# Fewer waits for weight loads, denominators without a transfer, and squares on VectorE in an eight-core transformer layer

## The chip, the cores and the metric

The kernel runs on the 8 cores of one Trainium2 chip. Each core has TensorE (matmuls, into the accumulators called PSUM), VectorE, ScalarE, GpSimd, and SyncE (SP), which mostly issues transfers; 16 DMA engines move the data between the memories. The metric is the time of the slowest core in microseconds (us), lower is better. Each core takes one half of the tokens of one of four sequences, in interleaved blocks of 128, so the cores exchange nothing.

## The reference

```
x = layernorm(x + attention(x))          # x: 4 sequences x 4096 tokens x 1024
x = layernorm(x + ffn(x))

attention: q = rms_norm(x Wq), 16 heads of 64, of which 32 channels enter the scores
           kv = x Wkv (128 wide); k = rms_norm(kv Wk); v = kv Wv (32 a head)
           probs = softmax(causal(q k^T / 8)); out = (probs v, padded to 64) Wo
ffn:       gate = silu(bitlinear(x, w_gate)); up = bitlinear(x, w_up)   # 1024 -> 4096
           out = bitlinear(gate * up, w_down)                           # 4096 -> 1024
bitlinear: weights rounded to -1, 0, 1 times a scale, activations to 8-bit steps
           by the largest value of their row
```

## The kernel before, in words

Instructions are not written straight to the engines. A small recorder (`Prog.emit`) collects for each engine a list of instructions with the semaphores each waits for and raises, and replays it. `cV`, `cA`, `cT` and `cG` are the counters of VectorE, ScalarE, TensorE and GpSimd; `cV.v` is their value at the moment of recording, so a wait for `(cV, cV.v)` is one for all VectorE work recorded so far. Every instruction of VectorE, ScalarE and GpSimd also waits for the one before it on its own engine (`set_auto`). Each engine works its list in order, SP and its transfers too.

Three stages follow one another.

*Stage 1* (to about 1430 us): GpSimd makes small constants (masks, selection matrices such as `ind4`) and then issues the first weight loads; keys, values and queries are projected, and in between the FFN's weights are quantized and stored to memory as `scr_g`, `scr_u` and `scr_d`.

*Stage 2* (attention): four rounds `tc` of 512 own tokens, in each four groups `gi` of four heads. A group runs over its blocks of 128 keys: four score matmuls (L697), one exponential over four heads (L716), on the diagonal a mask (L724), then matmuls with `dencol` into `ps_den` (sums of the probabilities; only rows 0, 32, 64 and 96 hold one, the others are zero, L741) and with the values into `ps_pv` (L757). At the group's end the four sums are copied (L782), moved by SP to a 4-partition tile `den4` (L784), clamped (L787), inverted (L789), split into two bf16 parts (L790, L791) and spread over the partitions by two matmuls with `ind4` (L793, L796); L799 copies the result and L802 multiplies. TensorE comes to the next group's scores only behind L796. After four groups, four blocks of 128 tokens are projected (L820) into the same accumulators `ps_den` and `ps_pv`; L831 and L835 add the input `xo_t` and sum, ScalarE squares and sums (L839), and a chain of small operations makes the layernorm, stored at L876.

*Stage 3* (FFN): `emit_xprep` loads 512 tokens (L946), quantizes them (L954 to L977) and has TensorE transpose them (L924, copied by L29 on VectorE and L30 on ScalarE). Then, for each of four rounds `tc`, eight blocks `io` of 512 inner channels: SP loads a gate and an up tile of 1 MB each (L1003, L1007) into one of two buffers, and for four token blocks eight gate matmuls (L1028) and eight up matmuls (L1034) run, ScalarE applies silu (L1042) and VectorE multiplies (L1048). Then the products are quantized and transposed (L1058 to L1078), the down-projection runs with its own weight loads (L1098, L1115), L1133 adds the input, the next round's tokens are prepared, and for each of four token blocks ScalarE squares (L1149) and the layernorm ends in a store (L1184), which SP issues ahead of the next round's weight loads.

Of the kernel before, what the change touches and what calls it, by code (L numbers as in the profile page):

```python
# [9 lines left out]
F32 = mybir.dt.float32  # L10
BF16 = mybir.dt.bfloat16
AF = mybir.ActivationFunctionType
ALU = mybir.AluOpType
# [8 lines left out]
D = 1024  # L22
# [67 lines left out]
def build_nc():  # L90
# [22 lines left out]
    P = Prog()  # L113
    t, v, s, g, y = "tensor", "vector", "scalar", "gpsimd", "sync"

    es = ExitStack()
    with es:
        sb = lambda name, shape, dt: es.enter_context(nc.sbuf_tensor(name, shape, dt))
# [5 lines left out]
        ind4 = sb("ind4", [4, 128], BF16)  # L124
# [3 lines left out]
        onesf = sb("onesf", [128, 128], F32)  # L128
        qg8 = sb("qg8", [128, 1], F32)
# [7 lines left out]
        sm = sb("sm", [128, 16], F32)  # L137
# [3 lines left out]
        cA = Ctr(es.enter_context(nc.semaphore("cA")))  # L141
        cV = Ctr(es.enter_context(nc.semaphore("cV")))
# [13 lines left out]
        with at:  # L156
# [9 lines left out]
            with s1:  # L166
# [24 lines left out]
                with ps1:  # L191
# [13 lines left out]
                                      incs=[(qSm, 16)])  # L205
                    _gprev = None
                    def _gchain(fn):
                        global _unused
                        nonlocal _gprev
                        _gprev = P.emit(g, fn, waits=([_gprev] if _gprev else []), incs=[(cG, 1)])  # L210
# [24 lines left out]
                    _gchain(lambda e: e.memset(qmax2[:], 0.0))  # L235
                    mk_const = _gprev
                    P.emit(v, lambda e: e.tensor_sub(maskD[:], maskD[:], mtmp[:]),
                           waits=[(qSm, mk_small[1]), (cG, mk_const[1])])
# [3 lines left out]
                           incs=[(cV, 1)])  # L242
                    P.emit(g, lambda e: e.dma_start(
                        out=wq_sb.rearrange("p (c n) -> p c n", c=8),
                        in_=dwq.rearrange("(c p) n -> p c n", p=128)), incs=[(qW, 16)], dma=True)
                    P.emit(g, lambda e: e.dma_start(
                        out=wkv_sb.rearrange("p (c n) -> p c n", c=8),
                        in_=dwkv.rearrange("(c p) n -> p c n", p=128)), incs=[(qW, 16)], dma=True)
                    P.emit(g, lambda e: e.dma_start(out=wk_sb[:], in_=dwk), incs=[(qW, 16)], dma=True)
                    mk_wload = P.emit(g, lambda e: e.dma_start(out=wv_sb[:], in_=dwv),  # L250
                                      incs=[(qW, 16)], dma=True)
# [104 lines left out]
                    for c5 in range((8 if STAGE > 2 else NB5) if STAGE >= 2 else 0):  # L356
# [4 lines left out]
                        w = [(qW, mk_wload[1])] if c5 == 0 else []  # L361
                        if c5 < 2:
                            w += [(qP[0], qP[0].v), (qP[1], qP[1].v)]
                        if mk_trdone[par5] is not None:
                            w.append(mk_trdone[par5])
                        mk_x = P.emit(g, lambda e, s0=s0, xst=xst: e.dma_start(
                            out=xst.rearrange("p (n f) -> p n f", n=4),
                            in_=dx[s0:s0 + 512, :].rearrange("(n p) f -> p n f", p=128)),
                            waits=w, incs=[(qX2[par5], 16)], dma=True)
# [12 lines left out]
                        for c in range(8):  # L382
                            w = [(cV, cV.v), (cA, cA.v)] if c == 0 else []
# [3 lines left out]
                                start=(c == 0), stop=(c == 7)), waits=w,  # L387
# [251 lines left out]
            with s2:  # L639
# [5 lines left out]
                den4 = b2("den4", [4, 512], F32)  # L645
                den4h = b2("den4h", [4, 512], BF16)
                den4l = b2("den4l", [4, 512], BF16)
# [7 lines left out]
                with ps2:  # L655
# [17 lines left out]
                    for tc in range(4 if STAGE >= 4 else 0):  # L673
# [3 lines left out]
                        mk_gd = None  # L677
                        mk_pvdone = None
                        for gi in range(4):
# [99 lines left out]
                            w = [mk_mmd]  # L779
                            if mk_gd is not None:  # L780
                                w.append((qD, mk_gd[1]))
                            mk_denevac = P.emit(v, lambda e: e.tensor_copy(  # L782
                                den_sb[:], ps_den[:]), waits=w, incs=[(cV, 1)])
                            mk_gd = P.emit(y, lambda e: e.dma_start(  # L784
                                out=den4[:], in_=den_sb[::32, :]),
                                waits=[mk_denevac], incs=[(qD, 16)])
                            P.emit(v, lambda e: e.tensor_scalar_max(  # L787
                                den4[:], den4[:], 1e-30), waits=[(qD, mk_gd[1])])
                            P.emit(v, lambda e: e.reciprocal(den4[:], den4[:]))  # L789
                            P.emit(v, lambda e: e.tensor_copy(den4h[:], den4[:]))  # L790
                            mk_hl = P.emit(v, lambda e: e.tensor_sub(  # L791
                                den4l[:], den4[:], den4h[:]), incs=[(cV, 1)])
                            P.emit(t, lambda e: e.matmul(  # L793
                                ps_bc2[:], ind4[:], den4h[:], start=True, stop=False),
                                waits=[(cV, mk_hl[1])])
                            mk_bc = P.emit(t, lambda e: e.matmul(  # L796
                                ps_bc2[:], ind4[:], den4l[:], start=False, stop=True),
# [8 lines left out]
                        for i4 in range(4):  # L806
# [5 lines left out]
                            for fh in range(2):  # L812
# [26 lines left out]
                            mk_sq = P.emit(s, lambda e: e.activation(  # L839
                                xo_t[:], r_t[:], AF.Square, accum_out=sm[:, 2:3]),  # L840
                                waits=[(cV, mk_r[1])], incs=[(cA, 1)])
                            P.emit(v, lambda e: e.tensor_add(
                                sm[:, 0:1], sm[:, 0:1], sm[:, 1:2]),
                                waits=[(cA, mk_sq[1])])
# [35 lines left out]
                        mk_denevac = (cV, cV.v)  # L880
                        mk_pvdone = (cV, cV.v)
# [5 lines left out]
        with s3:  # L887
# [21 lines left out]
            with ps3:  # L909
# [87 lines left out]
                for tc in range(4 if STAGE >= 5 else 0):  # L997
                    for io in range(8):
                        bi = io % 2
                        w = [(cV, cV.v)]  # L1000
# [147 lines left out]
                    for i4 in range(4):  # L1148
                        mk_sq = P.emit(s, lambda e, i4=i4: e.activation(  # L1149
                            hbuf[:, 0:D], r2f[:, i4 * D:(i4 + 1) * D], AF.Square,  # L1150
                            accum_out=sm[:, 2:3]), waits=[(cV, cV.v)], incs=[(cA, 1)])
                        P.emit(v, lambda e, i4=i4: e.tensor_add(
                            sm[:, 0:1], xsc2[:, 2 * i4:2 * i4 + 1],
                            xsc2[:, 2 * i4 + 1:2 * i4 + 2]), waits=[(cA, mk_sq[1])])
# [91 lines left out]
```

How the kernel before makes its waits and increments, by code:

```python
            def run(e):  # L74
                for fn, waits, incs in ops:
                    for h, v in waits:
                        e.wait_ge(h, v)
                    if fn is None:
                        assert not incs, "fn=None cannot carry incs"
                        continue
                    inst = fn(e)
                    for h, n in incs:
                        inst.then_inc(h, n)
```

## Time and profile before

| | |
|---|---|
| median of 3 runs | 4452.4 us (4446.27 to 4453.85) |
| the profiled execution: time, span of its slowest core | 4450.28 us, 4448.8 us |
| spans of the 8 cores | 4428.3 to 4448.8 us |
| busy: TensorE, weight loads, VectorE, ScalarE, GpSimd | 1733.0, 595.7, 1381.3, 930.2, 17.7 us |
| chain that ended last: TensorE, ScalarE, VectorE, DMA | 22%, 14%, 13%, 12% of the span |
| attention from, FFN from, end of the span | about 1430, 2652, 4449 us |

The profile is that of core 7. Busy times are averages over stages whose limits differ, so no engine looks full; which wait ends last in a stage has to be read from the waits and the timeline. The granted clock is TensorE's, as a share of 2.4 GHz, and is met at 1.0 and at 0.5 (1.2 GHz); a value between is a mean over time.

### The profile page before, as it was taken

To read this page: it belongs to the slowest core of one execution; us is meant where nothing else is said; L and a number is where in the kernel's file an instruction comes from. 1 tells how busy PE (TensorE), PEld (TensorE's weight loads), DVE (VectorE), ACT (ScalarE), POOL (GpSimd) and SP (SyncE) were. 2 spreads that over 40 slices of the span, in tenths; PEclk is the share of its full clock that TensorE was granted. 3 is DMA by queue.
4 is the path that set the end of the run, shared out by engine and by line. 5 is a ranking of instruction groups with operands and counts; after the bars stand their busy time and mean duration, and the time that the engine had idled before them with its cause. 6 is when DMAs were issued, how large, how long until landed. Compare 5 with 4: busy or idle time off the path is not lost.

```text
span 4448.8 us, 29544 instructions; the slowest of 8 cores (4428.3 to 4448.8 us)
## 1 busy us (share of the span) xinstructions
PE 1733.0 (39%) x8824; PEld 595.7 (13%) x8824; DVE 1381.3 (31%) x2357; ACT 930.2 (21%) x908; POOL 17.7 (0%) x49
## 2 busy tenths in 40 slices
PE   1102123201443334344344425644464445454544
PEld 0000001000111100000000002221122212221211
DVE  1453644444554321211200031152115211522151
ACT  1203012200001335355365620110101010101010
POOL 0000000000000000000000000000000000000000
PEclk9999655555655555555555557767676777687758
DMA  5344532234000000100100012202220222022202
GB/s 137 142 160 159 201 90 77 61 109 128 10 0 5 11 34 1 38 1 1 38 1 1 1 57 76 78 24 69 95 78 18 74 78 83 24 81 76 77 30 83
DMA packets 141090, 278.34 MB, mean 63 GB/s; under 512 B 8008, under 2 KB 106568, under 8 KB 134792
## 3 DMA queue, kind: packets, MB, share of 16 engines
q1 hardware_dynamic: 107384, 193.09, 13.1%
q10 hardware_dynamic: 24320, 67.12, 4.5%
q0 software_dynamic: 9232, 16.25, 2.3%
q8 instruction: 76, 1.25, 0.1%
q14 instruction: 78, 0.64, 0.0%
HBM read 250.61 MB, written 41.94 MB: 66 GB/s over the span
## 4 chain that ended last, share of the span: by engine, by line
PE 22%; ACT 14%; DVE 13%; DMA 12%; issue 5%; DVEq 1%; ACTq 0%; SPq 0%
PE ps_f L1028 6%; ACT PTb L716 6%; ACT PT L716 6%; DMA wubuf<-scr_u 6%; PE ps_f L1034 6%; PE ps_sc L697 4%; DMA wdbuf<-scr_d 4%; PE ps_f L1115 4%; DVE xsc L1058 2%; DMA xo_t<-xo 1%; PE ps_tf L924 1%; DVE den L789 1%; DVE hbuf L1070 1%; DVE hbuf L1074 1%; DVE hq L1078 1%
## 5 line engine op out<-in xcount | busy, mean ns | idle before, releaser
L1028 PE MATMUL ps_f<-wgbuf,xqT 128*128 128x512 bf16 x1024 | 295.2, 440 | 419.4 <-DMA wubuf<-scr_u 419.4
L1048 DVE SCALAR_TENSOR_TENSOR hbuf<-ps_f,xsc,gate_s 128x512 f32<-128x512 f32 x128 | 96.1, 751 | 774.2 <-ACT gate_s L1042 774.2
L697 PE MATMUL ps_sc<-qn,khat 32*128 32x512 bf16 (+3 forms) x1280 | 183.5, 532 | 384.5 <-ACT PT L716 205.0
L716 ACT ACTIVATE PT<-ps_sc,negMb 128x2048 bf16<-128x2048 f32 (+3 forms) x160 | 273.9, 1712 | 263.7 <-PE ps_bc L796 132.1
L716 ACT ACTIVATE PTb<-ps_sc,negMb 128x2048 bf16<-128x2048 f32 (+3 forms) x160 | 273.9, 1712 | 146.3 <-PE ps_sc L697 146.3
L1115 PE MATMUL ps_f<-wdbuf,hqT 128*128 128x512 bf16 x1024 | 260.5, 407 | 98.8 <-DMA wdbuf<-scr_d 75.2
L1034 PE MATMUL ps_f<-wubuf,xqT 128*128 128x512 bf16 x1024 | 270.0, 411 | 0.0
L1042 ACT ACTIVATE gate_s<-ps_f,xsc 128x512 f32<-128x512 f32 x128 | 88.0, 687 | 726.6 <-PE ps_f L1034 726.6
L724 DVE TENSOR_TENSOR PT<-PT,maskD 128x512 bf16<-128x512 bf16 x64 | 27.2, 425 | 650.7 <-ACT PT L716 650.7
L1028 PEld LDWEIGHTS ps_f<-wgbuf,xqT 128*128 128x128 bf16 x1024 | 108.0, 108 | 577.3 <-issue 487.4
L924 PE MATMUL ps_tf<-ident,hq 128*128 128x128 bf16 x512 | 71.9, 302 | 228.8 <-DVE hq L1078 214.4
L346 PE MATMUL ps_tr<-ident,xst 128*128 128x128 bf16 x384 | 52.2, 304 | 267.4 <-DVE xTc L29 180.1
L279 ACT ACTIVATE wqbuf_s<-wfbuf 128x1024 bf16<-128x1024 f32 (+1 forms) x48 | 91.7, 1910 | 288.8 <-DVE absacc L283 126.7
L416 PE MATMUL ps_ss<-kr2buf,ind4T 128*4 128x512 bf16 x32 | 18.7, 585 | 300.4 <-DVE krall L411 300.4
L1115 PEld LDWEIGHTS ps_f<-wdbuf,hqT 128*128 128x128 bf16 x1024 | 98.7, 103 | 259.6 <-issue 177.0
L697 PEld LDWEIGHTS ps_sc<-qn,khat 32*128 32x128 bf16 x1280 | 45.7, 100 | 632.8 <-issue 631.7
L1034 PEld LDWEIGHTS ps_f<-wubuf,xqT 128*128 128x128 bf16 x1024 | 109.2, 107 | 151.5 <-issue 53.7
L1129 DVE TENSOR_TENSOR sm<-swb,xsc 128x1 f32<-128x1 f32 x32 | 5.1, 159 | 345.7 <-PE ps_f L1115 343.2
L443 PE MATMUL ps_bc<-rkh,ind 4*128 4x512 bf16 x32 | 18.5, 579 | 217.4 <-DVE rkl L439 217.4
L422 ACT ACTIVATE sm<-sm 4x512 f32<-4x512 f32 x32 | 20.1, 629 | 378.7 <-DVE sm L419 378.7
L307 DVE TENSOR_SCALAR wfbuf<-wfbuf,sclw 128x1024 f32<-128x1024 f32 (+1 forms) x48 | 61.7, 1286 | 119.9 <-DMA wfbuf<-wdT 72.7
L741 PE MATMUL ps_den<-PTb,dencol 128*32 128x512 bf16 (+3 forms) x640 | 88.5, 542 | 24.8 <-DVE PTb L724 23.3
(221 smaller groups left out, 2313.8 us busy)
## 6 DMA issues: line engine op xcount, KB each, us to landing
wgbuf<-scr_g SPq DMA_DIRECT2D x32, 1024.0 KB, 5.3
wubuf<-scr_u SPq DMA_DIRECT2D x32, 1024.0 KB, 7.8
wfbuf<-wgT SPq DMA_DIRECT2D x8, 2048.0 KB, 10.0
wfbuf<-wgT ACTq DMA_DIRECT2D x8, 2048.0 KB, 8.9
wfbuf<-wuT SPq DMA_DIRECT2D x8, 2048.0 KB, 13.0
wfbuf<-wuT ACTq DMA_DIRECT2D x8, 2048.0 KB, 10.2
wfbuf<-wdT SPq DMA_DIRECT2D x32, 512.0 KB, 3.7
wfbuf<-wdT ACTq DMA_DIRECT2D x32, 512.0 KB, 4.1
```

The costliest lines, as they stand in the source:

```text
L279: mka = P.emit(s, lambda e, bi=bi, ncols=ncols: e.activation(wqbuf[bi][:, 0:ncols], wfbuf[bi][:, 0:ncols], AF.Abs, accum_out=sm[:, 0:1]), ...
L307: P.emit(v, lambda e, bi=bi, ncols=ncols: e.tensor_scalar(wfbuf[bi][:, 0:ncols], wfbuf[bi][:, 0:ncols], sclw[:, 0:1], MAGIC, ALU.mult, ALU ...
L697: e.matmul(ps_sc[:, j * 512 + stc:j * 512 + 512], khat[32 * j:32 * j + 32, gi * T + sc * 128: gi * T + sc * 128 + 128], qn[32 * j:32 * j + 32,
L716: mk_exp = P.emit(s, lambda e, stc=stc, pp=pp: e.activation(PTr[pp][:, :, stc:512], PSr[:, :, stc:512], AF.Exp, bias=negMb[:, 0:1]), waits ...
L741: smax=smax, pp=pp: e.matmul(ps_den[32 * j:32 * j + 32, stc:512], dencol[:], PTt[pp][:, j * 512 + stc: j * 512 + 512], start=(sc == 0), st ...
L924: P.emit(t, lambda e, k=k, bank=bank, src=srcs[k]: e.transpose(ps_tf[bank][:, k * 128:(k + 1) * 128], src, ident[:]), waits=w, incs=([(cT, ...
L1028: P.emit(t, lambda e, c=c, i4=i4, bi=bi, gb=gb: e.matmul(ps_f[:, gb:gb + 512], xqT[:, i4 * D + c * 128:i4 * D + c * 128 + 128], wgbuf[bi][ ...
L1034: P.emit(t, lambda e, c=c, i4=i4, bi=bi, ub=ub: e.matmul(ps_f[:, ub:ub + 512], xqT[:, i4 * D + c * 128:i4 * D + c * 128 + 128], wubuf[bi][ ...
L1042: e.activation(gate_s2[par][:], ps_f[:, gb:gb + 512], AF.Silu, scale=xsc[:, c8 + 3:c8 + 4]),
L1048: e.scalar_tensor_tensor(hbuf[:, i4 * INNER + io * 512: i4 * INNER + io * 512 + 512], ps_f[:, ub:ub + 512], xsc[:, c8 + 4:c8 + 5], gate_s2 ...
L1058: P.emit(v, lambda e, i4=i4, c8=c8: e.tensor_reduce(xsc[:, c8 + 5:c8 + 6], hbuf[:, i4 * INNER:(i4 + 1) * INNER], AX, ALU.max, apply_absolu ...
L1115: e.matmul(ps_f[:, ((2 + i4) % 4) * 512: ((2 + i4) % 4) * 512 + 512], hqT[:, i4 * INNER + io * 128: i4 * INNER + io * 128 + 128], wdbuf[bi ...
```

## The change

1. The weight loads of the gate-up stage no longer wait for `(cV, cV.v)`; what remains is that the matmuls which last used the buffer are done (`mk_wgu[bi]`).
2. The softmax denominators stay on their 128 partitions: clamp, reciprocal and the split into two parts run on 128x512 tiles, and the spreading matmuls use a new 128x128 selection matrix `bcsel`, which takes row 32j for the output rows 32j to 32j+31. The transfer and the 4-partition tiles go. GpSimd makes `bcsel` with a memset and four selections.
3. The sum of squares of both layernorms is made by VectorE (`scalar_tensor_tensor` with a sum) instead of ScalarE.
4. The accumulators `ps_den` and `ps_pv` are free for the next round as soon as L835 has read them, instead of after all VectorE work of the round.

```
@@ GpSimd's constants
+                    _gchain(lambda e: e.memset(bcsel[:], 1.0))
+                    for _j in range(4):
+                        _gchain(lambda e, _j=_j: e.affine_select(
+                            bcsel[:, 32 * _j:32 * _j + 32], bcsel[:, 32 * _j:32 * _j + 32],
+                            [[0, 32]], ALU.is_equal, 0.0, base=-32 * _j,
+                            channel_multiplier=1))
@@ end of a group of heads
-                            w = [mk_mmd]
-                            if mk_gd is not None:
-                                w.append((qD, mk_gd[1]))
-                            mk_denevac = P.emit(v, lambda e: e.tensor_copy(
-                                den_sb[:], ps_den[:]), waits=w, incs=[(cV, 1)])
-                            mk_gd = P.emit(y, lambda e: e.dma_start(
-                                out=den4[:], in_=den_sb[::32, :]),
-                                waits=[mk_denevac], incs=[(qD, 16)])
-                            P.emit(v, lambda e: e.tensor_scalar_max(
-                                den4[:], den4[:], 1e-30), waits=[(qD, mk_gd[1])])
-                            P.emit(v, lambda e: e.reciprocal(den4[:], den4[:]))
-                            P.emit(v, lambda e: e.tensor_copy(den4h[:], den4[:]))
+                            mk_denevac = P.emit(v, lambda e: e.tensor_scalar_max(
+                                den_sb[:], ps_den[:], 1e-30),
+                                waits=[mk_mmd], incs=[(cV, 1)])
+                            P.emit(v, lambda e: e.reciprocal(den_sb[:], den_sb[:]))
+                            P.emit(v, lambda e: e.tensor_copy(den4h2[:], den_sb[:]))
                             mk_hl = P.emit(v, lambda e: e.tensor_sub(
-                                den4l[:], den4[:], den4h[:]), incs=[(cV, 1)])
+                                den4l2[:], den_sb[:], den4h2[:]), incs=[(cV, 1)])
                             P.emit(t, lambda e: e.matmul(
-                                ps_bc2[:], ind4[:], den4h[:], start=True, stop=False),
+                                ps_bc2[:], bcsel[:], den4h2[:], start=True, stop=False),
                                 waits=[(cV, mk_hl[1])])
                             mk_bc = P.emit(t, lambda e: e.matmul(
-                                ps_bc2[:], ind4[:], den4l[:], start=False, stop=True),
+                                ps_bc2[:], bcsel[:], den4l2[:], start=False, stop=True),
                                 incs=[(cT, 1)])
@@ layernorm after attention
-                            mk_sq = P.emit(s, lambda e: e.activation(
-                                xo_t[:], r_t[:], AF.Square, accum_out=sm[:, 2:3]),
-                                waits=[(cV, mk_r[1])], incs=[(cA, 1)])
+                            mk_rlast = mk_r
+                            P.emit(v, lambda e: e.scalar_tensor_tensor(
+                                xo_t[:], r_t[:], 1.0, r_t[:], ALU.mult, ALU.mult,
+                                accum_out=sm[:, 2:3]))
                             P.emit(v, lambda e: e.tensor_add(
-                                sm[:, 0:1], sm[:, 0:1], sm[:, 1:2]),
-                                waits=[(cA, mk_sq[1])])
+                                sm[:, 0:1], sm[:, 0:1], sm[:, 1:2]))
@@ end of a round of attention
-                        mk_denevac = (cV, cV.v)
-                        mk_pvdone = (cV, cV.v)
+                        mk_denevac = mk_rlast
+                        mk_pvdone = mk_rlast
@@ weight loads of the gate-up stage
-                        w = [(cV, cV.v)]
+                        w = []
                         if mk_wgu[bi] is not None:
                             w.append(mk_wgu[bi])
@@ layernorm after the FFN
-                        mk_sq = P.emit(s, lambda e, i4=i4: e.activation(
-                            hbuf[:, 0:D], r2f[:, i4 * D:(i4 + 1) * D], AF.Square,
-                            accum_out=sm[:, 2:3]), waits=[(cV, cV.v)], incs=[(cA, 1)])
+                        P.emit(v, lambda e, i4=i4: e.scalar_tensor_tensor(
+                            hbuf[:, 0:D], r2f[:, i4 * D:(i4 + 1) * D], 1.0,
+                            r2f[:, i4 * D:(i4 + 1) * D], ALU.mult, ALU.mult,
+                            accum_out=sm[:, 2:3]))
...
```

## Rows read from the trace of the kernel before

**Rows 1.** Waits of the span: us in total, times, longest.
```profile
PE ps_f L1028 <- DMA wubuf<-scr_u: 419.4, 32, 38.3
...
PE ps_bc L793 <- DVE den4l L791: 132.0, 16, 8.6
```

**Rows 2.** Timeline around one weight load of round 1: start, us, what.
```profile
2793.12 0.75 DVE L1048 SCALAR_TENSOR_TENSOR hbuf<-ps_f,xsc,gate_s 128x512 f32<-128x512 f32 x1 [2.42 <-ACT gate_s L1042]
2793.99 0.36 SPq L1003 DMA_DIRECT2D wgbuf<-scr_g  x1
...
2802.64 3.57 PE L1028 MATMUL ps_f<-wgbuf,xqT 128*128 128x512 bf16 x8 [10.59 <-DMA wubuf<-scr_u]
...
2808.78 1.89 PE L1028 MATMUL ps_f<-wgbuf,xqT 128*128 128x512 bf16 x8
...
2817.42 1.89 PE L1034 MATMUL ps_f<-wubuf,xqT 128*128 128x512 bf16 x8
...
2829.78 0.59 PE L1028 MATMUL ps_f<-wgbuf,xqT 128*128 128x512 bf16 x1 [10.47 <-DMA wubuf<-scr_u]
```

**Rows 3.** Windows: stretch, busy us (count) of each engine, granted clock, DMA share, GB/s.
```profile
2787.00:2794.00 7.00, 5.05 (x24) 2.06 (x22) 1.50 (x2) 1.38 (x2) 0.00 (x0) 1.00 0.01 1
2794.00:2802.60 8.60, 0.00 (x0) 0.00 (x0) 0.00 (x0) 0.00 (x0) 0.00 (x0) 0.53 0.79 244
...
2687.00:2903.00 216.00, 131.70 (x514) 54.19 (x512) 24.31 (x33) 22.58 (x33) 0.00 (x0) 0.77 0.25 79
...
2990.00:3016.00 26.00, 19.79 (x85) 7.42 (x84) 0.00 (x0) 0.00 (x0) 0.00 (x0) 1.00 0.36 107
```

**Rows 4.** Timeline where rounds 1 and 2 of the FFN open.
```profile
2651.74 0.38 SPq L946 DMA_DIRECT2D x1f<-scr_x  x1
...
2687.26 0.59 ACT L30 COPY xqT<-ps_tf 128x512 bf16<-128x512 bf16 x1 [6.36 <-PE ps_tf L924]
2687.36 0.36 SPq L1003 DMA_DIRECT2D wgbuf<-scr_g  x1
...
2695.78 3.41 PE L1028 MATMUL ps_f<-wgbuf,xqT 128*128 128x512 bf16 x8 [8.67 <-DMA wubuf<-scr_u]
...
3114.60 19.97 SPq L1184 DMA_DIRECT2D y<-y_t  x4
...
3134.72 0.38 SPq L1003 DMA_DIRECT2D wgbuf<-scr_g  x1
...
3144.47 3.57 PE L1028 MATMUL ps_f<-wgbuf,xqT 128*128 128x512 bf16 x8 [38.32 <-DMA wubuf<-scr_u]
```

**Rows 5.** DMA issues: count, KB each, median us to landing.
```profile
wgbuf<-scr_g SPq DMA_DIRECT2D x32, 1024.0 KB, 5.3
wubuf<-scr_u SPq DMA_DIRECT2D x32, 1024.0 KB, 7.8
```

**Rows 6.** Timeline at the end of a group of heads, and one line group.
```profile
1542.09 0.69 DVE L782 COPY den_sb<-ps_den 128x512 f32<-128x512 f32 x1 [0.80 <-PE ps_pv L757]
...
1544.76 0.42 DVE L787 TENSOR_SCALAR den<-den 4x512 f32<-4x512 f32 x1 [1.98 <-DMA den<-den_sb]
1545.28 3.34 DVE L789 RECIPROCAL den<-den 4x512 f32<-4x512 f32 x1
...
L419 DVE TENSOR_SCALAR sm<-ps_ss 4x512 f32<-4x512 f32 x32 | 21.7, 679 | 29.1 <-PE ps_ss L416 29.1
```

**Rows 7.** Timeline around a square on ScalarE, and the group of L954.
```profile
1558.57 0.08 DVE L835 DVE_READ_ACCUMULATOR r_t<-ps_pv,xo_t 128x1 f32 x1
...
1560.12 0.16 DVE L842 TENSOR_TENSOR sm<-sm 128x1 f32<-128x1 f32 x1 [1.47 <-ACT xo_t L839]
...
L954 DVE TENSOR_REDUCE xsc<-x1f 128x1 f32<-128x1024 f32 x16 | 19.5, 1220 | 36.9 <-DMA x1f<-scr_x 35.7
```

**Rows 8.** Timeline of GpSimd's constants.
```profile
4.57 0.19 POOL L219 TENSOR_SCALAR_AFFINE_SELECT ind4T<-ind4T 128x4 bf16<-128x4 bf16 x1 [0.19 <-POOL ind4T L218]
...
5.72 0.29 POOL L222 TENSOR_SCALAR_AFFINE_SELECT ind<-ind 4x128 bf16<-4x128 bf16 x1 [0.19 <-POOL ind L221]
```

More of the change, by code:

```diff
@@ L128, in build_nc @@
         onesf = sb("onesf", [128, 128], F32)
+        bcsel = sb("bcsel", [128, 128], BF16)
         qg8 = sb("qg8", [128, 1], F32)
@@ L644, in build_nc @@
                 outcT = b2("outcT", [128, 2048], BF16)
-                den4 = b2("den4", [4, 512], F32)
-                den4h = b2("den4h", [4, 512], BF16)
-                den4l = b2("den4l", [4, 512], BF16)
+                den4h2 = b2("den4h2", [128, 512], BF16)
+                den4l2 = b2("den4l2", [128, 512], BF16)
                 den_sb = b2("den_sb", [128, 512], F32)
@@ L676, in build_nc @@
                         mk_denevac = None
-                        mk_gd = None
                         mk_pvdone = None
@@ L1148, in build_nc @@
                     for i4 in range(4):
-                        mk_sq = P.emit(s, lambda e, i4=i4: e.activation(
-                            hbuf[:, 0:D], r2f[:, i4 * D:(i4 + 1) * D], AF.Square,
-                            accum_out=sm[:, 2:3]), waits=[(cV, cV.v)], incs=[(cA, 1)])
+                        P.emit(v, lambda e, i4=i4: e.scalar_tensor_tensor(
+                            hbuf[:, 0:D], r2f[:, i4 * D:(i4 + 1) * D], 1.0,
+                            r2f[:, i4 * D:(i4 + 1) * D], ALU.mult, ALU.mult,
+                            accum_out=sm[:, 2:3]))
                         P.emit(v, lambda e, i4=i4: e.tensor_add(
                             sm[:, 0:1], xsc2[:, 2 * i4:2 * i4 + 1],
-                            xsc2[:, 2 * i4 + 1:2 * i4 + 2]), waits=[(cA, mk_sq[1])])
+                            xsc2[:, 2 * i4 + 1:2 * i4 + 2]))
                         P.emit(v, lambda e: e.tensor_scalar_mul(
```

## The prediction

> **What bounds the kernel now.** The profile was read in this order. First the list of waits, which says what TensorE stands still for. Its largest entry outside the attention loop is L1028, the first gate matmul after a weight load, waiting for the up-weights' transfer: 419.4 us in 32 waits [rows 1]. Next among what the change touches is L793, the matmul that spreads the softmax denominators over the partitions, waiting for VectorE: 132.0 us in 16 waits [rows 1]. Second, the timeline around one such weight load, because a sum of waits does not say what orders them. The reader is to see a strict sequence there: the last product of one inner block (L1048) starts at 2793.12 and ends at 2793.87, SP issues the next gate load only at 2793.99, and TensorE, which has no other work, starts again at 2802.64 [rows 2]. Two buffers exist for each weight, but they do nothing: the load asks for all of VectorE's work so far, so it never runs beside matmuls. Third, the windows: during the gap the DMA engines move 244 GB/s, over the whole gate-up stage only 79 GB/s at a mean granted clock of 0.77 [rows 3]. So the gate-up stage of each round (four rounds, one for each 512 tokens) is bound in turn by a transfer and by matmuls, never by both at once.
>
> **Part one: the load's wait (L1000).** Between two inner blocks of a round there are 7 steps, in 4 rounds 28. One step costs from the start of the last group of eight matmuls at 2817.42 to the first matmul after the load at 2829.78, 12.36 us [rows 2]. When the weights are there already, the next group would follow as groups do inside a block: 2808.78 to 2817.42 is five groups, 1.73 us each, 216 ns for a matmul. That gives back 10.63 us a step. As a check, the 419.4 us less the four waits that open a round (8.7 us, and three of up to 38.3) leave 296, or 10.6 for each of 28 [rows 1, 4].
>
> The gap also costs clock. After it, the first 16 matmuls take from 2802.64 to 2808.78, 6.14 us [rows 2], where two groups at full rate take 3.46; the granted clock in the gap is 0.53, close to its lower level of 1.2 GHz, and before the gap (the last 7 us of the block that ends there) TensorE ran at its upper level, 1.00 [rows 3]. With no gap between blocks the clock has no reason to fall, so a step gives back another 2.68 us. Together 13.31 us by 28 steps, 372.7 us; a block takes 64 matmuls by 0.216, 13.8 us, instead of 27.1.
>
> Does the load fit under a block? The load of block n+2 now waits for the matmuls of block n alone, and has block n+1 as cover. Gate and up load land 5.3 and 7.8 us after their issues [rows 5], which lie 0.4 us apart, so 8.2 to 8.6 us against 13.8: about 5 us of slack, which the loads of all cores may use up before anything is lost. SP carries nothing else between these loads. ScalarE and VectorE need some 2 us behind each pair of groups (3.45 us) and stay hidden, as they do inside a block now. I take the whole 372.7; the bound below comes with the rivals.
>
> Where a round opens, two cases differ. In round 1 SP sends the load of the tokens at 2651.74, and after the change the loads of blocks 0 and 1 right behind it. They are in long before ScalarE copies the last transposed piece at 2687.26, ending at 2687.85, while now the load leaves at 2687.36 and TensorE starts at 2695.78 [rows 4]. TensorE would start at about 2688.1: 7.7 us gained. The tokens' load is ahead in the same queue, and gate landing 2.9 us before up [rows 5] says that a queue serves what is ahead first; at worst it shares, and up to 7.7 us is given back. In rounds 2 to 4 SP still has the four output stores ahead of the load: they run from 3114.60 to 3134.57, the load follows at 3134.72 and TensorE at 3144.47 [rows 4]. That wait, about 38 us with VectorE's tail in it, stays: nothing gained, and the load of block 1, now directly behind, has block 0 as cover. Its price if it shared the engines equally would be one load, 8.2 us, in each of three rounds, 25 us.
>
> **Part two: the denominators.** Now L782 copies them at 1542.09, SP moves four rows to four partitions, L787 clamps them at 1544.76 and L789 starts at 1545.28 [rows 6]: 3.19 us. Afterwards one clamp reads PSUM and the reciprocal follows it. The clamp should take what the copy takes, 0.69 us, and 0.11 us lie between two operations: 0.80 us, 2.39 less. The rest works on 128 partitions instead of 4, at equal width. That VectorE's time goes with the width and not with the partitions is seen where a 4x512 operation on PSUM takes 679 ns and the 128x512 copy 0.69 us [rows 6]; no 128x512 reciprocal is in the trace, so the 3.34 us of the reciprocal [rows 6] is taken over. (If it were longer by x, 16x is lost.) The spreading matmuls keep 512 columns. TensorE stands in order behind this chain in all 16 groups, so the gain is whole: 16 by 2.39, 38.2 us.
>
> **Part three: squares on VectorE (32 places).** Between the end of VectorE's work at 1558.65 and its next operation at 1560.12 lie 1.47 us, in which ScalarE squares and sums [rows 7]. Instead VectorE does a 128x1024 operation itself. The nearest rows: a 128x1024 reduction takes 1.22 us [rows 7], and with 0.11 us on either side that is 1.44; two 128x512 operations of the new kind, 0.75 us each [rows 2], would be 1.50 and with the gaps 1.7. I take no change. Bounds: 1 us gained to 7 us lost in all. ScalarE loses work that nobody waited for. The earlier releases of the denominator and value accumulators at the end of a round cover only matmuls behind an exponential that is later anyway: nothing.
>
> **Part four: five more constants on GpSimd** stand ahead of its first weight loads. A 128x4 selection costs 0.38 us with its gap, a 4x128 one 0.48 [rows 8], so five cost 1.9 to 2.4 us; I add 2.1.
>
> **The sum.** 372.7 + 7.7 + 38.2 - 2.1 = 416.5 us off the profiled execution's 4450.3 us, 4033.8. The median of the runs, 4452.4, is 2.1 us above that execution, so 4035 us is forecast.
>
> **The rivals.**
> *A: dense matmuls are granted less clock.* Now no stretch of matmuls is longer than a block. Afterwards every core multiplies for some 110 us without a pause, all eight at once. For it: this load occurs nowhere in the trace. Against it: in the down-projection's window, where all cores multiply in the same phase of work, 85 matmuls in 26 us went at a granted clock of 1.00 [rows 3], and only the levels 1.2 and 2.4 GHz are met. If the gate-up stage kept its present mean of 0.77 [rows 3], a block would take 13.8/0.77, 17.9 us, 4.1 more in 28 blocks: 115 us, time 4150.
> The Trainium skill's page "TensorE: Matmul & The Clock Gate" (Part 1: The HAM clock gate) has a rule for this case: once three cores of a die run dense matmuls, a peak-current limiter holds the die at 13/16 of the clock, depending on the data. By that page a block would be an estimated 17.0 us and the kernel about 4124. No row of this trace shows such a level, though the down-projection would come near its condition.
> *B: the transfers do not hide.* The cores' demand doubles from 79 GB/s to about 2.1 MB in 13.8 us, 152 GB/s, against 244 seen in a burst [rows 3]. It decides from a load longer than 13.8 us, 1.6 times today's. At twice today's, 17 us, each of some 24 steps loses 3 us: 4107.
> *C: the change doesn't release the loads,* because something else on SP is late. Only part two is left: 4414. The code gives no such wait.
> *D, the slower side: TensorE is held at 1.2 GHz from its first dense stretch to the end of each round.* A cold matmul takes 0.426 us (3.57 us for eight, less the 0.16 us tail that a warm group shows over its step [rows 2]). A block is then 27.3 us, the step as long as now; the first block of each round loses another 10 us; and in the down-projection 256 matmuls go from 0.306 us (26 us for 85 [rows 3]) to 0.426, 31 us a round. 4450 + 5 + 41 + 124 - 44 is 4576. It turns the sign once matmuls average above about 0.43 us over both stages. Against it speaks every warm group of the trace.
>
> **Chances.** Forecast as summed 0.76, with its own range of 4015 to 4055 (part three's bound, the openings of the rounds, some uneven loads); A 0.15; B 0.05; C 0.02; D 0.02. The range runs from 4012 to 4125: the forecast's own, B, and the milder half of A. A difference of 0.2% is about what a measurement of this kernel can tell from none. Faster by more: 0.97; within: 0.01; slower: 0.02.
>
> **What would show it.** L1028's wait for the up-weights falls from 419 to some 115 us, all in three waits; blocks follow 13.8 us apart; the stage's granted clock rises to 0.95 or more, and its DMA rate to about 150 GB/s. L793's wait falls by 38 us to 94, the reciprocal stays at 3.34 us. If the steps are 17 us at a clock near 0.8, A is right; if they are longer with waits for a transfer, B; if the load's issue still follows L1048, C. The prediction is wrong most likely where nothing in the trace has run: matmuls without pause on all cores, beside transfers.

## The result, and the profile after

The changed kernel takes 4031.2 us (median of 8 runs, 4028.6 to 4052.2), the one before 4451.9 us beside it (8 runs). The ratio is 0.9064, with a 95% interval of 0.905 to 0.9078. The forecast was 4035.

The profiled execution took 4035.4 us; its slowest core is core 4, with a span of 4033.8 us (all cores 4005.4 to 4033.8). In the changed kernel the lines from the constants to the middle of attention lie a few further down and those of the FFN two further up: L1028 of before is L1026 now, L793 is L791, L1048 is L1046.

The list of waits of the changed kernel (us in total, times, longest), where [rows 1] had 419.4 and 132.0:

```profile
PE ps_f L1026 <- DMA wubuf<-scr_u: 118.5, 3, 40.1
...
PE ps_bc L791 <- DVE den4l L789: 93.3, 16, 6.2
```

Only the three waits that open rounds 2 to 4 are left; the 28 between blocks are gone. The timeline of round 1 (start, us, what) shows how a block ends now, where [rows 2] had the load behind the last product and a 10.6 us gap:

```profile
2668.29 1.89 PE L1026 MATMUL ps_f<-wgbuf,xqT 128*128 128x512 bf16 x8
2670.02 1.89 PE L1032 MATMUL ps_f<-wubuf,xqT 128*128 128x512 bf16 x8
2671.74 1.89 PE L1026 MATMUL ps_f<-wgbuf,xqT 128*128 128x512 bf16 x8
2671.99 0.36 SPq L1001 DMA_DIRECT2D wgbuf<-scr_g  x1
...
2685.56 1.89 PE L1026 MATMUL ps_f<-wgbuf,xqT 128*128 128x512 bf16 x8
2685.80 0.36 SPq L1001 DMA_DIRECT2D wgbuf<-scr_g  x1
```

Block 0 ends with the group at 2670.02, block 1 follows at 2671.74 as any group follows another, and block 2's load leaves at 2671.99, when block 0's buffer is free. The next block is at 2685.56: 13.82 us a block. The windows of the changed kernel (stretch, busy us and count of TensorE, weight loads, VectorE, ScalarE and GpSimd, granted clock, DMA share, GB/s):

```profile
2651.00:2672.00 21.00, 17.79 (x74) 7.82 (x75) 4.39 (x7) 2.65 (x4) 0.00 (x0) 0.77 0.00 1
...
3024.00:3110.00 86.00, 86.00 (x401) 38.96 (x399) 18.77 (x25) 17.18 (x25) 0.00 (x0) 1.00 0.49 150
```

Once a round is under way the clock stays at its upper level of 2.4 GHz for the whole 86 us while 150 GB/s come in; [rows 3] had 0.77 and 79 GB/s over the stage.

The end of a group of heads, where [rows 6] had 3.19 us between the copy's start and the reciprocal's:

```profile
1541.48 0.69 DVE L784 TENSOR_SCALAR den_sb<-ps_den 128x512 f32<-128x512 f32 x1 [0.74 <-PE ps_pv L762]
1542.27 3.35 DVE L787 RECIPROCAL den_sb<-den_sb 128x512 f32<-128x512 f32 x1
```

It is 0.79 us now, and the reciprocal on 128 partitions takes the 3.35 us that it took on 4. The square on VectorE, where [rows 7] had 1.47 us:

```profile
1555.75 0.08 DVE L833 DVE_READ_ACCUMULATOR r_t<-ps_pv,xo_t 128x1 f32 x1
1555.94 1.23 DVE L838 SCALAR_TENSOR_TENSOR xo_t<-r_t 128x1024 f32<-128x1024 f32 x1
1557.09 0.08 DVE L838 DVE_READ_ACCUMULATOR xo_t<-r_t 128x1 f32 x1
1557.28 0.16 DVE L841 TENSOR_TENSOR sm<-sm 128x1 f32<-128x1 f32 x1
```

From the end of VectorE's work at 1555.83 to 1557.28 are 1.45 us: nothing gained, nothing lost. And the openings of rounds 1 and 2, for [rows 4]:

```profile
2616.97 0.38 SPq L944 DMA_DIRECT2D x1f<-scr_x  x1
2617.40 0.50 SPq L1001 DMA_DIRECT2D wgbuf<-scr_g  x1
2617.94 4.12 SPq L1005 DMA_DIRECT2D wubuf<-scr_u  x1
...
2654.50 0.58 ACT L30 COPY xqT<-ps_tf 128x512 bf16<-128x512 bf16 x1 [6.08 <-PE ps_tf L922]
2655.23 3.57 PE L1026 MATMUL ps_f<-wgbuf,xqT 128*128 128x512 bf16 x8 [0.88 <-ACT xqT L30]
...
2996.49 0.39 SPq L1001 DMA_DIRECT2D wgbuf<-scr_g  x1
...
3008.70 3.57 PE L1026 MATMUL ps_f<-wgbuf,xqT 128*128 128x512 bf16 x8 [40.11 <-DMA wubuf<-scr_u]
```

From the tokens' load to the first gate matmul round 1 takes 38.3 us instead of 44.0, 5.8 gained. In round 2 the load takes 12.2 us from its issue to the first matmul instead of 9.8. Both are numbers of the slowest core, core 4 here and core 7 before; the other cores differ, as the experiments show.

### The profile page after: what moved, and what is told of

Read it like the earlier page. It is cut to its first block, busy times and chain, and to the rows that moved or that the text cites. A ratio compares the mean times of both kernels' runs of the same rounds, so it can differ in the third digit from the quotient of the medians.

```text
span 4033.8 us, 29371 instructions; the slowest of 8 cores (4005.4 to 4033.8 us)
## 1 busy us (share of the span) xinstructions
PE 1666.5 (41%) x8824; PEld 580.0 (14%) x8824; DVE 1414.8 (35%) x2405; ACT 893.0 (22%) x844; POOL 18.7 (0%) x54
## 4 chain that ended last, share of the span: by engine, by line
PE 22%; DVE 14%; ACT 14%; DMA 7%; issue 5%; DVEq 1%; ACTq 0%; SPq 0%
ACT PTb L721 7%; ACT PT L721 7%; PE ps_f L1026 6%; PE ps_f L1032 6%; PE ps_sc L702 4%; PE ps_f L1113 4%; DMA wdbuf<-scr_d 4%; DVE xsc L1056 2%; PE ps_tf L922 1%; DMA xo_t<-xo 1%; DVE den_sb L787 1%; DVE hbuf L1068 1%; DVE hq L1076 1%; DVE hbuf L1072 1%; DMA x1f<-scr_x 1%
## 5 line engine op out<-in xcount | busy, mean ns | idle before, releaser
L1026 PE MATMUL ps_f<-wgbuf,xqT 128*128 128x512 bf16 x1024 | 248.6, 387 | 119.3 <-DMA wubuf<-scr_u 118.5
L1032 PE MATMUL ps_f<-wubuf,xqT 128*128 128x512 bf16 x1024 | 245.4, 383 | 0.0
L1046 DVE SCALAR_TENSOR_TENSOR hbuf<-ps_f,xsc,gate_s 128x512 f32<-128x512 f32 x128 | 96.1, 751 | 401.1 <-ACT gate_s L1040 401.1
L1026 PEld LDWEIGHTS ps_f<-wgbuf,xqT 128*128 128x128 bf16 x1024 | 101.1, 99 | 244.1 <-issue 127.7
L746 PE MATMUL ps_den<-PTb,dencol 128*32 128x512 bf16 (+3 forms) x640 | 88.6, 542 | 25.2 <-DVE PTb L729 23.8
```

The lines of the kernel that those rows point to most:

```text
L746: smax=smax, pp=pp: e.matmul(ps_den[32 * j:32 * j + 32, stc:512], dencol[:], PTt[pp][:, j * 512 + stc: j * 512 + 512], start=(sc == 0), st ...
L1026: P.emit(t, lambda e, c=c, i4=i4, bi=bi, gb=gb: e.matmul(ps_f[:, gb:gb + 512], xqT[:, i4 * D + c * 128:i4 * D + c * 128 + 128], wgbuf[bi][ ...
L1032: P.emit(t, lambda e, c=c, i4=i4, bi=bi, ub=ub: e.matmul(ps_f[:, ub:ub + 512], xqT[:, i4 * D + c * 128:i4 * D + c * 128 + 128], wubuf[bi][ ...
L1046: e.scalar_tensor_tensor(hbuf[:, i4 * INNER + io * 512: i4 * INNER + io * 512 + 512], ps_f[:, ub:ub + 512], xsc[:, c8 + 4:c8 + 5], gate_s2 ...
```

## The experiments

All ran on 8 cores; each ratio is to the kernel before on the same chip.

### The parts alone

**The loads' wait alone,** in the kernel before:

```
-                        w = [(cV, cV.v)]
+                        w = []
```

> The kernel before with part one alone (the gate-up loads lose their wait for VectorE). The forecast's sum: 372.7 us at the 28 steps plus 7.7 us at the first opening off some 4452, 4072, a ratio of 0.9145; with the opening loads of a round sharing the DMA engines, as the changed kernel's trace shows (about 8 us in all), 4080. Rival: the parts help each other (less VectorE waiting lets the loads gain more), then this run alone gives clearly less than 370 us.

Measured: 4061.6 us, ratio 0.9137 (0.9122 to 0.9152), which is 386 us off 4447.6. **Everything else without it,** the same line put back in the changed kernel:

> The changed kernel with the loads' wait for VectorE put back, so denominators, squares, constants and the earlier release alone. The forecast's sum: 38.2 us minus 2.1 us off 4452, 4416, a ratio of 0.992. If squares on VectorE cost up to their bound of 7 us, 4423. If the parts add up, this gain and that of the loads alone make the whole of 420 us.

Measured: 4405.5 us, ratio 0.9912 (0.9896 to 0.9929), 42 us off. The forecast's 380 and 36 lie in both intervals, and 386 and 42 make 428, where the whole change gains 417 of 4451.9 by its ratio. Each of the three gains is known to 6 or 7 us, so the sum agrees with the whole to about what can be told: no help or hindrance between the parts is seen, and one of up to some 10 us is not excluded. The earlier release of the accumulators was not run by itself. At the start of round 2 of attention the first denominator matmul (L741, now L746) starts 2.65 us after the start of the exponential ahead of it in the kernel before and 2.66 us in the changed one, so there nothing had waited for the release.

**Both squares back on ScalarE,** in the changed kernel (code shortened):

```
-   P.emit(v, scalar_tensor_tensor(xo_t, r_t, 1.0, r_t, mult, mult, accum_out=sm[:, 2:3]))
+   mk_sq = P.emit(s, activation(xo_t, r_t, AF.Square, accum_out=sm[:, 2:3]),
+                  waits=[(cV, mk_r[1])])          # and the same behind the FFN
```

> The changed kernel with both sums of squares back on ScalarE. The forecast took this edit at nothing, bounds 1 us gained to 7 us lost: this run should be within 0.1% of the changed kernel, a ratio to the kernel before of 0.906. Rival: moving the squares to VectorE frees hand-overs between engines and is worth 0.5 us in each of 32 places; then this run is 16 us slower than the changed kernel, ratio 0.910.

Measured: 4026.7 us, ratio 0.9063 (0.9049 to 0.9077), beside 0.9064 for the changed kernel. The rival's 0.910 lies outside; the edit is worth nothing, to within some 0.2%.

### Is it the gap that costs the clock?

The kernel before, loads waiting as before, with matmuls in the gap whose results nobody uses:

```
                         mk_wgu[bi] = (cT, cT.v)
+                        if io < 7:
+                            for k in range(48):
+                                P.emit(t, lambda e, k=k: e.matmul(ps_f[:, 1024:1536],
+                                    xqT[:, (k % 8) * 128:(k % 8) * 128 + 128],
+                                    xqT[:, 0:512], start=True, stop=True))
```

> The kernel before, loads waiting as before, but TensorE runs 48 extra matmuls of 512 columns on data it has (results unused) behind each of the first seven blocks of a round, about 10.4 us of the 10.6 us gap; output unchanged. If the idle gap is what lowers the clock, the first 16 matmuls of a block take 3.5 us instead of 6.1, the mean step falls from 27.1 to about 24.5, and the kernel gains up to 28 by 2.7, 75 us: 4377, ratio 0.983. If the clock falls for another reason than the gap (the transfer, the change of buffers), nothing is gained: 4452.

Measured: 4366.7 us, ratio 0.9825 (0.981 to 0.9839), 81 us gained by adding 1344 matmuls, where up to 75 were expected. The traces say where: on the mean of the eight cores a round takes 429.6 us from its first gate matmul to that of the next round instead of 448.0, which is 73 us in four rounds, and the FFN stage began 6 us earlier in this execution, in a part that the edit does not touch. Its timeline at one step:

```profile
3156.89 10.52 PE L1058 MATMUL ps_f<-xqT 128*128 128x512 bf16 x48
...
3158.99 0.36 SPq L1003 DMA_DIRECT2D wgbuf<-scr_g  x1
...
3167.72 1.89 PE L1028 MATMUL ps_f<-wgbuf,xqT 128*128 128x512 bf16 x8 [0.31 <-DMA wubuf<-scr_u]
```

The load still leaves behind the last product and takes as long, but the group behind it now takes 1.89 us where [rows 2] had 3.57. The same buffers change and the same transfer lands, and the clock doesn't fall, neither here nor in any other of the 28 steps of this core. The step shrinks from 27.1 to 24.6 us (this block began at 3143.08). So of the 13.3 us that the change gives back a step, the part put down to the clock is real and due to the gap.

### How much cover does a load need?

The load of block n+2 waits also for one token block of block n+1, then for two:

```
+                            if io > 0 and i4 == 0:          # second run: i4 == 1
+                                mk_wgu[1 - bi] = mk_gu      # inside block n+1
...
-                        mk_wgu[bi] = (cT, cT.v)
+                        if io == 7:
+                            mk_wgu[bi] = (cT, cT.v)
```

> The changed kernel with each load of block n+2 waiting also for the first token block of block n+1: it leaves about 3.45 us later. The forecast says a load needs 8.2 to 8.6 us from its issue and has 13.8, so 5 us of slack: no change, ratio to the kernel before 0.906. If the slack is less than claimed (transfers slowed by the other cores' steady demand, 11 us or more), about 1 us or more is lost in each of 24 steps: 4055 and above, ratio 0.911.

> The same with two token blocks, 6.9 us later: 6.9 plus 8.6 is 15.5 against 13.8, so 1.7 to 2 us are lost in each of 24 steps, 41 to 48 us, and TensorE idles briefly at each step (idle too short for the clock to fall much, else up to 2.7 us more a step, 65 us): 4072 to 4145. If transfers under matmuls were much faster than in the gap of before, nothing would be lost.

Measured: 4026.1 us, ratio 0.9067 (0.9042 to 0.9091), no loss; and 4092.2 us, ratio 0.9213 (0.9197 to 0.9229), 66 us more, between the 41 to 48 expected of the waits alone and the some 110 expected if the clock fell at every step.

In the first, five of the steps on the profiled core waited 0.35 to 0.8 us (on five of the other cores none did):

```profile
3052.36 0.36 SPq L1001 DMA_DIRECT2D wgbuf<-scr_g  x1
...
3062.99 1.89 PE L1026 MATMUL ps_f<-wgbuf,xqT 128*128 128x512 bf16 x8 [0.35 <-DMA wubuf<-scr_u]
```

This load takes 10.6 us from its issue to the matmuls; those of the next two steps take 11.1 and 10.9. In the second run a load of the profiled core takes 8.8 us and, sent 6.9 us later, makes TensorE wait for 2: its slack is 5 us, as forecast. So the slack is 5 us where a load takes its usual time, and about 3 where it takes 2 us longer; what makes it longer on some cores and in some rounds stays open. The timeline of gate groups in round 2 of the second run shows why its loss is above the two microseconds of waiting:

```profile
3101.14 1.89 PE L1026 MATMUL ps_f<-wgbuf,xqT 128*128 128x512 bf16 x8 [1.93 <-DVE hbuf L1048]
...
3117.15 2.58 PE L1026 MATMUL ps_f<-wgbuf,xqT 128*128 128x512 bf16 x8 [2.04 <-DVE hbuf L1048]
3122.28 1.89 PE L1026 MATMUL ps_f<-wgbuf,xqT 128*128 128x512 bf16 x8
...
3134.88 3.23 PE L1026 MATMUL ps_f<-wgbuf,xqT 128*128 128x512 bf16 x8 [2.07 <-DVE hbuf L1048]
```

(The profile names a VectorE product as releaser; its work was long done, and by the code only the load and two older marks are waited for, so it is the load.) Each step has a wait of 2 us. Behind the one at 3101.14 the matmuls go on at full rate, and the step is 16.0 us. Behind the one at 3117.15 the clock has fallen: the first group takes 2.58, and the step is 17.7 us. A 2 us pause brought the clock down behind 11 of the 24 waits of this core; the 10.6 us pause of before did so in all 28 steps of its profiled core.

### Is there enough bandwidth?

Two more loads of 1 MB a block into `hqT`, idle in this stage, from the third block of a round on; the matmuls wait for them too (code shortened):

```
+                        for r in range(2 if io > 1 else 0):
+                            mk_u = P.emit(y, dma_start(out=hqT[... (2 * bi + r) ...],
+                                in_=(sg if r else su)[... io ...]), incs=[(qGU[bi], 16)])
```

> The changed kernel with two further loads of 1 MB in every block from the third of a round on, into a buffer that is idle in this stage; the matmuls wait for them too; output unchanged. All cores then ask for 4 MB a block. At the 250 GB/s of a burst that is 16.8 us against 13.8 us of matmuls, so about 3 us more in each of 24 steps: 4103, ratio 0.922. If steady demand of all cores is served at the same rate as bursts, this is what comes out; if the memory gives less when all cores load without pause (rival B's mechanism), the loss is larger, at 200 GB/s 7 us a step, 4200.

Measured: 4060.8 us, ratio 0.9139 (0.9118 to 0.9159). Twice the traffic costs 33 us, 1.4 us in each of the 24 steps, half of what was expected. The window of this kernel's slowest core:

```profile
3049.00:3140.00 91.00, 84.79 (x383) 37.52 (x384) 17.88 (x24) 15.80 (x23) 0.00 (x0) 0.98 0.76 234
```

It moves 234 GB/s beside the matmuls for 91 us, against the 150 of the changed kernel. What was wrong in the expectation is its rate: the 250 GB/s of a burst hold the start of a load of 2 MB, and here that start is paid once for 4 MB. Two steps in a row took 31.3 us together, 4.2 MB in 15.7 us each or 268 GB/s:

```profile
3049.85 3.14 PE L1032 MATMUL ps_f<-wgbuf,xqT 128*128 128x512 bf16 x8 [2.05 <-DVE hbuf L1052]
...
3081.17 1.89 PE L1032 MATMUL ps_f<-wgbuf,xqT 128*128 128x512 bf16 x8 [1.85 <-DVE hbuf L1052]
```

Windows inside the first of them show that even this load leaves the DMA engines room: once under way it moves 330 GB/s, and behind it they stand still until the next is issued.

```profile
3053.00:3063.00 10.00, 10.00 (x46) 4.44 (x45) 1.50 (x2) 2.06 (x3) 0.00 (x0) 0.96 1.02 330
3063.00:3065.50 2.50, 2.50 (x13) 1.15 (x12) 0.75 (x1) 0.00 (x0) 0.00 (x0) 1.00 0.01 3
```

Rival B is out by a wide margin.

### Why does a round's first load take longer?

The load of block 1 waits for the first token block of block 0:

```
+                        if io == 1:
+                            w.append(mk_first)      # matmuls of block 0, token block 0
```

> The changed kernel with the load of block 1 of each round held until the first token block of block 0 has been multiplied. In the changed kernel's trace the first load of rounds 2 to 4 takes 9.7 to 11.1 us where it took 8.5 to 8.6 before, and the tokens' load of round 1 takes 9.7 instead of 7.9, since the loads of block 1 now run beside them. Held back, they should take their old times: 8 us in all, 0.2%, ratio 0.904. If the load of block 1 then comes too late for block 1 (3.45 or 6.1 us of cover lost of 16.3, 8.6 needed), nothing is gained.

Measured: 4024.9 us, ratio 0.9062 (0.9044 to 0.908): no difference from the changed kernel. The list of waits still has this, on the slowest core:

```profile
PE ps_f L1028 <- DMA wubuf<-scr_u: 117.4, 3, 40.4
```

Over the eight cores the three waits sum to 112.8 to 117.4 us here (mean 114.2), to 113.3 to 118.5 in the changed kernel (mean 114.7), and to 113.9 to 115.1 in the kernel before (mean 114.4). So the excess is one of single cores, two of eight in the changed kernel's profile, and it is there with block 1's load held back too. The tokens' load of round 1 says the same: from its issue to VectorE's first operation on it go 8.1 to 8.3 us on every core before; in the changed kernel 8.3 on four cores and 9.3 to 10.1 on the other four; here 8.2 to 8.6 on five and 9.2 to 10.2 on three. The explanation by block 1's load has fallen. The kernel with the loads alone changed has block 1's load in the same place and sums of 114.6 to 121.7. What the excess comes from, perhaps the other cores' loads and stores, stays open.

### Going further: the opening of rounds 2 to 4

**The output stores issued by GpSimd,** so that SP is free for the loads:

```
-                        mk_yst = P.emit(y, lambda e, tc=tc, i4=i4: e.dma_start(
+                        mk_yst = P.emit(g, lambda e, tc=tc, i4=i4: e.dma_start(
```

> The changed kernel with the output stores issued by GpSimd instead of SP. The forecast said that rounds 2 to 4 open late because SP has the four stores ahead of the weight loads. Without them the loads of block 0 are in before the transposes end; TensorE starts some 38 us earlier, but has only two accumulator pairs and waits for VectorE, which is in its layernorm tail until then. What is gained is the load, 12.2 us, and up to two token blocks done ahead, 6 to 9 us: 15 to 21 us in each of three rounds, 3971 to 3990 us, ratio 0.892 to 0.896. If SP's order is not what holds the loads, nothing changes.

Measured: 3991.6 us, ratio 0.8988 (0.897 to 0.9006), about 12 us a round where 15 to 21 were expected: the load's 12.2 us came, the two token blocks ahead did not. TensorE did not start 38 us earlier:

```profile
L1026 PE MATMUL ps_f<-wgbuf,xqT 128*128 128x512 bf16 x1024 | 248.6, 387 | 76.0 <-DVE sm L1170 50.2 <-DVE sm L1168 25.0 <-ACT xqT L30 0.9
```

This is its line group (busy us, mean ns, idle before and what ended it): 25 us of waiting are left in each of the three rounds, laid to VectorE's small operations. By the code the first matmul waits for no such thing, but for `(cA, cA.v)`, all ScalarE work recorded so far. **The same with the marks of the transposed copies in its place:**

```
-                                        w.append((cA, cA.v))
+                                        w += mk_xt      # last copies of xqT
```

> The run with stores on GpSimd opened rounds 2 to 4 with TensorE waiting 25 us instead of the hoped-for 1. Theory: its first matmul also waits for all ScalarE work recorded so far (cA.v), and that now includes the last exponential of the layernorm tail. Here it waits for the last transposed copies of ScalarE and VectorE alone. TensorE should then start within 1.5 us of the last copy in each round, multiply two token blocks and wait again until VectorE is through its tail: by the rows of the earlier run the remaining two token blocks (9.6 us from a cold start) begin at about 3004 instead of all four at 3001, which ends 3 us earlier a round, 9 us in all, 0.2%: about 3982. Rival: something on VectorE holds the first matmul (the profile named L1170 and L1168); then nothing changes in the 25 us.

Measured: 3994.6 us, ratio 0.8971 (0.8956 to 0.8985). The expected gain of 0.2% is too small for the time to show or to exclude; the profile settles the question:

```profile
2972.69 3.57 PE L1027 MATMUL ps_f<-wgbuf,xqT 128*128 128x512 bf16 x8 [1.19 <-ACT xqT L30]
...
2999.95 3.57 PE L1027 MATMUL ps_f<-wgbuf,xqT 128*128 128x512 bf16 x8 [17.28 <-DVE hbuf L1047]
```

TensorE opens round 2 with 1.2 us of waiting, multiplies two token blocks and then waits 17.3 us for the accumulators, with its clock fallen again (3.57). So the ScalarE mark was the wait, and the layernorm tail, which VectorE (and ScalarE, for its Ln and Exp) works off first, is what stands behind it.

**The tail spread over the next round's blocks,** with the stores on GpSimd (code shortened):

```
+   if tc > 0 and io == 0: mk_tl = tail_stats(i4)          # square (into y_t), mean, variance
+   if tc > 0 and io == 1 and i4 == 0: ...                 # one Ln and Exp on 128x4
+   if tc > 0 and io in (2, 3) and i4 in (0, 2):
+       mk_yst = tail_out(tc - 1, 2 * (io - 2) + i4 // 2)  # scale, store
-   for i4 in range(4):                                    # tail behind the round
+   for i4 in range(4 if tc == 3 else 0):
```

> As stores_pool, and the layernorm tail of rounds 1 to 3 is spread over blocks 0 to 3 of the next round (sums behind block 0's products, one Ln and Exp for all four token blocks, the scaled outputs in blocks 2 and 3); the last round's tail stays. VectorE has 2.7 us free of each 3.45 us. TensorE then opens a round right behind the transposes: about 38 us less in each of three rounds, 115 us, less some stalls where VectorE is late: 3915 to 3935, ratio 0.88. Rival: VectorE's and ScalarE's added work between the products holds TensorE by as much as was saved, ratio 0.90 or above.

Measured: 3926.5 us, ratio 0.8842 (0.8825 to 0.8858), within the 3915 to 3935 expected, the fastest of all and some 100 us below the changed kernel. Its line group of gate matmuls, and round 2's gate-up stage as a window:

```profile
L1061 PE MATMUL ps_f<-wgbuf,xqT 128*128 128x512 bf16 x1024 | 248.6, 387 | 7.9 <-ACT xqT L30 4.6 <-DVE hbuf L1081 3.3
```

```profile
2968.00:3084.00 116.00, 113.46 (x512) 50.55 (x512) 38.01 (x71) 24.83 (x36) 2.16 (x4) 0.98 0.40 130
```

The opening waits have shrunk from 118.5 us to 4.6 us. VectorE works 38.0 of 116 us and holds TensorE up for 3.3 us in all.

## Why the prediction was right

**The loads.** Every term showed as written: 28 waits gone, a step of 13.82 us (forecast 13.8), the clock at its upper level. On the mean of the eight cores a round takes 354.3 us instead of 448.0 from its first gate matmul to the next round's, 375 us for four rounds. The loads alone gave 386 us for a forecast of 380 with the opening of round 1. The split into idle time and clock was tested by filling the gap, which gave 81 us where 75 were expected.

**The opening of round 1** was taken at 7.7 us. It gave 5.8 on the core shown, whose tokens' load took 10.0 us instead of 8.1, and 7.5 on core 7 (36.55 us from the tokens' load to the first gate matmul, 44.04 before), where that load took 8.3. The price of the forecast is right where the load keeps its time; the bound allowed for the rest, but by a sharing of the DMA engines with block 1's load, and holding that load back changed nothing.

**Rounds 2 to 4** were taken at nothing. Core 4, the slowest now, lost 3.3 us in all against itself before (118.5 against 115.1 us of three waits); the mean of the cores did not move. That is inside the stated bound of 25, again not by the sharing named there.

**The denominators** gave 38.7 us (132.0 to 93.3) for 38.2, with the reciprocal's time unchanged by the number of partitions (3.34 and 3.35 us). The time of the kernel says the same less sharply: everything but the loads gave 42 us, plus or minus 7, for 36.

**The squares** gave nothing, as taken: 1.45 against 1.47 us, and a ratio that stays when they are moved back.

**The constants** were taken at 2.1 us. GpSimd's timeline has the last of the old ones at 10.06 and the first weight load at 12.46, 1.8 us later than before; that these 1.8 us reach the end of the kernel was not tried:

```profile
10.06 0.09 POOL L236 MEMSET qmax<- 4x4 f32 x1 [0.18 <-POOL kmax L235]
...
12.46 1.05 POOL L250 DMA_DIRECT2D wq_sb<-wq  x1 [0.31 <-issue]
```

No large errors cancelled: the terms that the runs can price alone each came out within a few microseconds.

**The rivals.** A (less clock when all cores are dense) did not happen: 1.00 for 86 us, and 0.97 to 1.00 on the other cores in 80 us windows of the same stage, the lowest where a window reaches past the stage's end. The Trainium skill, page "TensorE: Matmul & The Clock Gate" (Part 1: The HAM clock gate), says that three dense cores of a die bring it to 13/16 of the clock, depending on the data. Here eight were dense at once and no such level was met; which property of this load spares it (the weights are -1, 0 and 1) was not tried. B was excluded by doubling the traffic, C by the loads' issue at the end of TensorE's block, and D by blocks of 13.82 us.

## What to carry to other kernels

A wait for "all that this engine has been given so far" costs most on a queue that should run ahead: two buffers and a wait for the last consumer of the buffer alone let an 8 us transfer hide under 14 us of matmuls. Price such a gap with what follows it, too: a fifth of the loads' gain was not the idle time but the slow matmuls behind it. And when a wait goes, look for the next one behind it; here it was the order of stores on the same queue, then a catch-all mark of another engine, then a tail of work that could be spread over the next round.

## What the runs showed of the hardware that was not expected

SP itself is held while loads pile up. In the changed kernel's round 1 the first three loads behind the tokens' load keep SP for 0.50, 4.12 and 4.63 us, where a lone gate load takes 0.36. Work that SP should issue promptly should not stand behind several large loads.

With the loads doubled, one core moved 234 GB/s for 91 us beside matmuls at a granted clock of 0.98, and 330 GB/s over 10 us of it, while the others moved 167 to 212 GB/s in the same 91 us; the changed kernel asks for 150.

The time of a load is not the same on all cores: at equal code and size, the tokens' load took 8.3 us on four cores and 9.3 to 10.1 on the other four.
